# Gate rows of the last FFN stage: turned by VectorE in 32x32 blocks instead of by TensorE

## What was changed

The gates are no longer turned by TensorE. `gate_b` writes them into the first 16 columns of `cwq` (128 x 32, the other 16 columns are zeroed once at the start), ordered by expert and then by tile, waits for its own end, and VectorE's transpose turns `cwq` in blocks of 32x32 into `cwt`: partition 32 j + 4 e + n then holds the gates of expert e for the tokens 32 j to 32 j + 31 of tile n. SP waits for `ff1_cwt` and stores `cwt` with four DMAs (one for each j), 16 pieces of 32 numbers each, so that `gates` has the same contents as before. The broadcast that reads it back is the same; ahead of the first one SP now waits until the last values of the cross-attention have been computed (`xa1_pv`), since the place it writes holds probabilities. TensorE's `gate_rows` and ScalarE's copy are gone, and with them the waits for `ff1_ctev`; those that kept an order which is still needed wait for `ff1_cwt`. `cwT` (4 KB on a partition) goes, `cwq` and `cwt` (0.4 KB) come.

```diff
@@ buffers
-        cwT = sb("cwT", [E1, 2, HALF])
+        cwq = sb("cwq", [P, QUAD])
+        cwt = sb("cwt", [P, 2, QUAD])
@@ SP
             for Hf in range(2 * R1):
                 hf = Hf % 2
-                sp.wait_ge(s("ff1_ctev"), 1 + Hf + 1)
-                sp.dma_start(gates[hf], cwT[:, hf, :]).then_inc(s("ff1_gates"), 16)
-                sp.wait_ge(s("ff1_gates"), 16 * (Hf + 1))
+                sp.wait_ge(s("ff1_cwt"), Hf + 1)
+                for j in range(P // QUAD):
+                    rows = gates[hf].rearrange("e (n j r) -> j (e n) r", j=P // QUAD, r=QUAD)[j]
+                    sp.dma_start(rows, cwt[QUAD * j:QUAD * j + 4 * E1, hf, :]).then_inc(s("ff1_gates"), 16)
+                sp.wait_ge(s("ff1_gates"), 64 * (Hf + 1))
+                if Hf == 0:
+                    sp.wait_ge(s("xa1_pv"), G + G * B)
                 sp.dma_start(cwb[:, E1 * hf:E1 * hf + E1, :], gates[hf].partition_broadcast(P)
                              ).then_inc(s("ff1_cwb%d" % hf), 16)
@@ ScalarE
-            def gate_rows(Hf, hf, bank=7):
-                act.wait_ge(s("ff1_ct"), Hf + 1)
-                act.activation(cwT[:, hf, :], ps[0:E1, bank, :], ACT.Copy).then_inc(s("ff1_ctev"), 1)
-                    if u == 3:
-                        gate_rows(H0 + 1, 1)
-                    if u == 7 and not last:
-                        gate_rows(H0 + 2, 0)
@@ VectorE
+            own.mark(v.memset(cwq[:, :], 0.0))
-            def gate_b(Hf):
+            def gate_b(Hf, hf):
                 m = 4 * E1
                 dve.wait_ge(s("ff1_th"), Hf + 1)
-                v.scalar_tensor_tensor(cw[:, 0:m], dif[:, 0:m], 1.0, selh[:, 0:m], ALU.add, ALU.mult
-                                       ).then_inc(s("ff1_cwd"), 1)
+                own.step(v.scalar_tensor_tensor(cwq[:, 0:m].rearrange("p (e n) -> p n e", n=4),
+                                                dif[:, 0:m].rearrange("p (n e) -> p n e", e=E1), 1.0,
+                                                selh[:, 0:m].rearrange("p (n e) -> p n e", e=E1), ALU.add, ALU.mult))
+                v.transpose(cwt[:, hf, :], cwq[:, :]).then_inc(s("ff1_cwt"), 1)
-            per = 2 * 1 + 2 * 9
+            per = 2 * 1 + 2 * 9 + 2 * 1
@@ TensorE
             def logits(Hf, hf, r, bank=7):
-                pe.wait_ge(s("ff1_ctev"), Hf + 1)
+                if not isinstance(Hf, int) or Hf > 0:
+                    pe.wait_ge(s("ff1_cwt"), Hf)
-            def gate_rows(Hf, bank=7):
-                pe.wait_ge(s("ff1_cwd"), Hf + 1)
-                for n in range(4):
-                    last = pe.transpose(ps[0:E1, bank, n * P:n * P + P], cw[:, n * E1:n * E1 + E1], ident[:, :])
-                last.then_inc(s("ff1_ct"), 1)
                     if u == 3:
-                        pe.wait_ge(s("ff1_ctev"), 1 + H0 + 2)
                         pe.wait_ge(s("ff1_xs"), H0 + 2)
                     if u == 7 and not last:
-                        pe.wait_ge(s("ff1_ctev"), 1 + H0 + 3)
                         pe.wait_ge(s("ff1_xs"), H0 + 3)
                     if not (last and u == 7):
                         up(U0 + u + 1, u + 1)
-                    if u == 2:
-                        gate_rows(H0 + 1)
-                    if u == 6 and not last:
-                        gate_rows(H0 + 2)
             down(0, 0)
-            pe.wait_ge(s("ff1_ctev"), 2)
+            pe.wait_ge(s("ff1_cwt"), 1)
```

More of the change, by code:

```diff
@@ L516, in _ @@
                 act.sem_inc(s(L + "_oT"), 1)
-            act.sem_inc(s("ff1_ctev"), 1)
             for name, dst, src in (("ident", ident[:, :], "ident"), ("ctx", ctxT[:, :], "ctxT"),
@@ L793, in round_ @@
                         gate_tanh(H0 + 2)
-            def first_gate_rows():
-                gate_rows(0, 0, 6)
-                gelus(0, 0, (1,))
             attention("xa1", True,
@@ L801, in _ @@
                        6: lambda: act.activation(warm[:, :], one_row[:, :], ACT.Gelu_apprx_tanh),
-                       7: lambda: gate_tanh(0), 9: lambda: gelus(0, 0, (0,)), 10: first_gate_rows,
+                       7: lambda: gate_tanh(0), 9: lambda: gelus(0, 0, (0,)), 10: lambda: gelus(0, 0, (1,)),
                        12: lambda: gelus(0, 0, (2,)), 15: lambda: gelus(0, 0, (3,))},
@@ L1204, in round_ @@
                     if u == 1:
-                        gate_b(H0 + 1)
+                        gate_b(H0 + 1, 1)
                     if u == 5 and not last:
-                        gate_b(H0 + 2)
+                        gate_b(H0 + 2, 0)
                     if last and u == 7:
@@ L1216, in _ @@
             attention("xa1", True, "ff1",
-                      {3: first_split, 5: lambda: gate_a(0, 0, 6), 9: lambda: gate_b(0),
+                      {3: first_split, 5: lambda: gate_a(0, 0, 6), 9: lambda: gate_b(0, 0),
                        11: lambda: split_gelus(0, 0, (0,)), 12: lambda: split_gelus(0, 0, (1, 2))},
@@ L1230, in _ @@
             split_gelus(2, 2)
-            gate_b(1)
+            gate_b(1, 1)
             combine(1, 1, 0)
             round_(0, False, 2)
-            per = 2 * 1 + 2 * 9
+            per = 2 * 1 + 2 * 9 + 2 * 1
             with dve.Fori(1, R1 - 1) as r:
@@ L1691, in rest_up @@
                 up(0, 0, (2, 3))
-                gate_rows(0, 6)
             def late_tokens():
```

## What the kernel has to compute

```python
for r in range(R):                      # R = 4 rounds, E = 4 experts, F = 512
    flat = cur.reshape(-1, h)           # 1024 tokens x 128
    logits = flat @ Wg[r] + bg[r]
    vals, idx = jax.lax.top_k(logits, TOPK)          # TOPK = 2
    w = jax.nn.softmax(vals, axis=-1)
    cw = jnp.sum(jax.nn.one_hot(idx, E) * w[..., None], axis=1)   # tokens x experts
    hmid = jax.nn.gelu(jnp.einsum('nh,ehf->enf', flat, W1) + b1[:, None, :])
    y = jnp.einsum('enf,efh->enh', hmid, W2) + b2[:, None, :]
    out = jnp.einsum('ne,enh->nh', cw, y)
    cur = cur + out.reshape(b, s, h)
```

## Baseline

| | us |
|---|---|
| median of 3 runs | 507.17 (506.59 to 507.32) |
| the profiled execution | 508.19 |
| its span, first to last instruction | 506.4 |
| TensorE busy | 442.2 (87%) |
| VectorE busy | 345.5 (68%) |
| ScalarE busy | 308.7 (61%) |
| GpSimd busy | 145.3 (29%) |

### Its profile

How to read it: one execution, slowest core, us unless ns; L and a number is a source line. 1 busy time by engine, 2 the same in 40 slices (tenths; PEclk the granted TensorE clock), 3 DMA queues, 4 the chain that set the end, 5 groups by cost and what they waited for, 6 DMA issues and landing times.

```text
span 506.4 us, 8238 instructions
## 1 busy us (share of the span) xinstructions
PE 442.2 (87%) x2662; PEld 341.1 (67%) x2662; DVE 345.5 (68%) x945; ACT 308.7 (61%) x605; POOL 145.3 (29%) x212
## 2 busy tenths in 40 slices
PE   2898999978983898569898897999999999999994
PEld 1576777747731686457777665687878787878783
DVE  3567777596379575567778767868676776768663
ACT  1577677541255433135666476877787878787881
POOL 7282201222065200134654431222222222222222
PEclk9999999998797899859999999999999999999998
DMA  8214441000400000000111002020202112020201
GB/s 298 67 45 140 133 135 31 1 1 2 166 1 0 0 2 1 0 21 23 33 30 25 23 1 83 1 85 0 84 1 85 28 56 72 12 85 0 83 2 41
DMA packets 14053, 24.03 MB, mean 47 GB/s; under 512 B 4000, under 2 KB 10784, under 8 KB 12608
## 3 DMA queue, kind: packets, MB, share of 16 engines
q1 hardware_dynamic: 13584, 22.71, 14.0%
q10 hardware_dynamic: 432, 0.85, 0.4%
HBM read 19.29 MB, written 0.59 MB: 39 GB/s over the span
## 4 chain that ended last, share of the span: by engine, by line
PE 36%; issue 7%; DVE 6%; POOL 2%; ACT 2%; POOLq 0%; DVEq 0%
PE ps L1676 5%; PE ps L1714 4%; PE ps L1713 4%; PE ps L1712 4%; PE ps L1678 4%; PE ps L1677 4%; DVE masked L918 2%; POOL xnT L506 2%; PE ps L1385 2%; PE ps L1342 2%; PE ps L1653 1%; PE ps L1352 1%; DVE odif L953 1%; ACT bigr L769 1%; PE ps L1397 1%
## 5 line engine op out<-in xcount | busy, mean ns | idle before, releaser
L1176 DVE TENSOR_TENSOR bigr<-ps,bigr 128x512 fp32r<-128x512 f32 x128 | 86.1, 688 | 51.6 <-ACT ps L770 51.6
L769 ACT ACTIVATE bigr<-ps,b 128x512 fp32r<-128x512 f32 x128 | 90.0, 703 | 32.3 <-PE ps L1678 32.3
L631 ACT ACTIVATE big<-ps 128x512 f32<-128x512 f32 (+1 forms) x128 | 69.0, 549 | 47.8 <-PE ps L1352 45.9
L770 ACT ACTIVATE ps<-ps,b 128x512 f32<-128x512 f32 x128 | 86.8, 678 | 0.0
L506 POOL TENSOR_TENSOR xnT<-xnT,big 128x512 f32<-128x512 f32 x32 | 41.4, 1293 | 148.6 <-DVE big L1184 148.6
L1342 PE MATMUL ps<-bigr,qk 128*128 128x256 f32 (+1 forms) x256 | 63.1, 333 | 6.7 <-DVE nmax L925 2.8
L1676 PE MATMUL ps<-k1hi,w1hi 128*128 128x512 f32 x128 | 52.8, 412 | 2.7 <-DVE bigr L1176 2.3
L925 DVE TENSOR_REDUCE nmax<-ps 128x2 f32<-128x512 f32 x64 | 42.7, 688 | 17.3 <-PE ps L1342 16.8
L1342 PEld LDWEIGHTS ps<-bigr,qk 128*128 128x128 f32 x256 | 40.8, 198 | 20.3 <-issue 12.0
L1712 PE MATMUL ps<-bigr,w2hi 128*128 128x512 f32 x128 | 51.0, 398 | 0.0
L1678 PE MATMUL ps<-k1lo,w1hi 128*128 128x512 f32 x128 | 50.6, 395 | 0.0
(11 more groups left out here) (194 smaller groups left out, 802.4 us busy)
## 6 DMA issues: line engine op xcount, KB each, us to landing
big<-gates SPq DMA_DIRECT2D x8, 1024.0 KB, 4.7
bigr<-qk SPq DMA_DIRECT2D x112, 32.0 KB, 1.9
wi<-in_wi SPq DMA_DIRECT2D x4, 512.0 KB, 4.3
wo<-in_wo SPq DMA_DIRECT2D x4, 512.0 KB, 4.4
big<-in_sel SPq DMA_DIRECT2D x1, 1024.0 KB, 8.7
wo<-in_w SPq DMA_DIRECT2D x1, 1024.0 KB, 4.8
wi<-in_w SPq DMA_DIRECT2D x1, 1024.0 KB, 6.9
x<-in_x SPq DMA_DIRECT2D x1, 512.0 KB, 4.4
```

The costliest lines, as they stand in the source:

```text
L631: act.activation(prob[:, h % 8, c], ps[:, 2 + h % 2, c], ACT.Exp, scale=DH ** -0.5).then_inc(s(L + "_exp"), 1)
L769: act.activation(ghi[:, u % 2, c, :], ps[:, c, :], ACT.Gelu_apprx_tanh, bias=b1[:, u % E1, c:c + 1])
L770: act.activation(ps[:, c, :], ps[:, c, :], ACT.Gelu_apprx_tanh, bias=b1[:, u % E1, c:c + 1]).then_inc(s("ff1_gel"), 1)
L1176: v.tensor_tensor(glo[:, u % 2, c, :], ps[:, c, :], ghi[:, u % 2, c, :].bitcast(f32), ALU.subtract).then_inc(s("ff1_glo"), 1)
```

## On the chip

Run time went down by 1.1%.

| | before | after |
|---|---|---|
| median, us (6 runs each) | 507.23 | 501.31 |
| ratio, 95% interval | | 0.9888 (0.9852 to 0.9925) |
| profiled execution, us | 508.19 | 499.50 |
| its span, us | 506.4 | 497.8 |

The prediction was 501.5 us, 5.7 us faster; the medians lie 5.9 apart. The traces settle it better.

A forecast was written before the change was run, and what follows sets the result against it. The prediction took TensorE to bound the last FFN stage; 3.6 us for transposes and 2.1 for the stall make 5.7, from a median of 507.17 to 501.5 us. The range was 499.8 to 504.0.

The forecast's parts named there:

- TensorE sets the end: In the last FFN stage a TensorE microsecond is a kernel microsecond; other engines' work is free while they keep up.
- Part 1, transposes: TensorE's gate transposes go: 0.45 us at each of eight halves, 3.6 us in all.
- Part 2, the stall: Ahead of `up` at u = 3 and 7, TensorE's wait for ScalarE's copy goes: 2.1 us over seven places.
- Nothing late stands there: At `up` after the change, the remaining wait is met and the PSUM banks are free in time.
- Part 3: ScalarE's copy goes, 8 x 0.57 us; beyond TensorE's wait for it, worth nothing.
- Part 4: VectorE gets a wait and a transpose behind `gate_b`: 0.4 us inserted eight times, price nothing.
- cover of 2.5 us: VectorE's subtraction of chunk 0 may start as late as 400.2 against 397.67 before `up` is held up.
- Part 5: On SP one store becomes four, issued at 0.26 us each; no saving or cost while the slack holds.
- The slack: Time from the gates' broadcast landing to the `combine` that needs it: 8.6 us after the change, 6.0 before.
- under 3 us: Sign that the forecast is right: SP's distance from store to broadcast stays below 3 us.
- The sum: Whole kernel: 3.6 us for transposes plus 2.1 for the stall, 5.7 us gained.
- rival D: No difference, if ScalarE or VectorE becomes the pace; also covers moved SBUF buffers, without a price; chance 0.04.

The follow-up runs named there:

- e4: Changed kernel with 8 or 16 more VectorE transposes in `gate_b`, each waited for: 500.70 us with 8, 520.04 with 16, against 506.97 for the kernel before.
- e5: Changed kernel with the four scratch stores done 3 or 5 times, each waited for: 501.15 us with 3, 526.98 with 5, against 506.97 for the kernel before.
- e7: Changed kernel with ScalarE's copy put back, waited for by nobody: 501.13 us, against 505.42 for the kernel before.
- e1: Kernel before without TensorE's two waits for ScalarE's copy ahead of `up`: 505.21 us, against 506.57 for the kernel before.
- e2: Changed kernel with the TensorE transposes put back for seven of eight halves, result unused: 504.93 us, against 506.57 for the kernel before.
- e3: Changed kernel with one more, already met, TensorE wait ahead of `up` at u = 3 and 7: 501.49 us, against 506.57 for the kernel before.
- e8: Kernel before with the changed kernel's SBUF layout: 509.46 us in one run, against 508.08 for the kernel before.
- e6: Changed kernel with the SBUF layout of the kernel before: 500.87 us, against 505.42 for the kernel before.

## Looking back

### Why the prediction was right

Point by point, in its own steps.

- **TensorE sets the end.** Right: the moves on the other engines (e4 with eight, e5 with three rounds, e7) cost nothing, those on TensorE cost their full length (e1, e2).
- **Part 1, transposes.** 0.45 each from the distance of the matmuls around them; e2 gives 0.44. The gain of the first half, carried through the tail of the attention, is 0.43 (16.51 to 16.08). Sum 3.5 us of 3.6.
- **Part 2, the stall.** 2.1 us counted from starts; e1 gives 2.25. "Nothing late stands there" held, as e1 and e3 show.
- **Part 3.** Free, shown by e7.
- **Part 4.** Right. The transpose measured 0.21 us for the 0.2 taken, and 0.30 us were inserted for 0.4. The cover of 2.5 us was confirmed by e4 (2.4), with chunk 0 as the binding one instead of chunk 3.
- **Part 5.** The issue of a store was mis-sized: 0.42 us each for 0.26, so 1.3 us more to the broadcast rather than 0.8. The slack came out at 8.1 for 8.6. The sign "under 3 us" for the store-to-broadcast distance held at six of the eight places (3.46 and 3.11 at the others). The Trainium skill's rule in "DMA: Bandwidth & Descriptors" (Specifications), that pieces under 512 bytes are read, modified and written, speaks against these stores; they did take those tenths more, on a path where nobody waits. Whether the rule is the reason isn't shown, as no run here separates the size of the pieces from their number.
- **The sum.** 5.7 us predicted, 5.0 by the traces, 5.9 and 4.6 by the two pairs of medians. The parts that were named add up to 5.74 (3.06 + 2.25 + 0.43). What was missing is a term for the moved buffers: rival D names them without a price, and the sum has nothing for them. The layout takes back 0.35 (e8) to 0.56 (e6). 5.74 less these is 5.2 to 5.4, so 0.2 to 0.4 stays unassigned.
- **A median as near as 0.2 us to the forecast is luck.** The second pair of medians gave 4.6 instead of 5.7. The trace is the better judge, and by it the forecast was 0.7 too high.

### What to carry to other kernels

On the engine that sets the pace, cost an operation by the distance of the starts around it, with and without it; the busy share showed neither the 0.37 us stalls nor the difference between 0.27 us durations and 0.11 us of real cost each. Work taken off that engine is paid in full, and what takes its place is free up to a cover that can be worked out beforehand from who must have finished when: here 2.5 us on VectorE and 8 us on the DMA path, and e4 and e5 found both limits near where they had been read. A distance that was read once and is then multiplied should be read at every place first: five rounds of stores took 13.5 us at some halves and 15.2 at another. When the sum is off by a few tenths of a per cent, compare the lengths of the same groups of instructions in both traces before looking for a wait: a buffer that changes its size also moves everything behind it.

### What the runs showed of the hardware that I had not expected

- The place of the operands in SBUF changes the pace of fp32 matmuls slightly: twelve of 128x128x512 took 2.74 us with one layout and 2.79 with the other, 0.5 us over the stage.
- TensorE's clock fell to its lower level behind pauses of 2.55 to 4.03 us (five of them, in e4 with sixteen and e5 with five rounds: steps of 0.43 instead of 0.23) and did not behind the repeated pauses of 1.46 to 1.52 us in e4. Where the loop was paced by the DMA (e5) this cost next to nothing, in the tail of the attention about 1.1 us (e4). The same thing ahead of the stage goes with the differences of 4 to 5 us between the runs of one kernel, about as much as this change is worth.
- The distance from the first store to the broadcast varied within one trace with the same instructions: 13.5 to 15.2 us for five rounds, 8.1 to 10.6 for three.
- VectorE's transpose of 128x32 fp32 takes 0.21 us, and 0.24 us a piece when each waits for the one before.
- A store of 16 pieces of 128 bytes took SP 0.42 us to issue in the loop (1.69 for four), one of 4 rows of 2 KB 0.26 us.
